# Weighted values of two attentions: which operand of the matmul is stationary, and the output transposed

## What was changed

In both attentions the weighted values take the values as the stationary operand and the transposed probabilities as the moving one. Each head writes its own group of output columns of the array, so that its result lies in its own partitions of the bank: 32 partitions for each of four heads in the cross attention, 64 for each of two heads in the local one. The bank then holds the output transposed, and the transposes "To" fall away. In their place the reciprocals are spread over all 512 columns by VectorE and transposed by TensorE ("Ti"), ScalarE copies them to SBUF, and VectorE scales the bank by them into oT; ScalarE and VectorE then split oT. The local attention works on a pair of heads every second step, with four buffers for the transposed probabilities. The last step of the cross attention goes from 26 to 28, that of the local one from 40 to 41. The local stage has the same scaling and splitting as the cross attention, with steps of its own.

```diff
--- before.py
+++ after.py
@@ -101,14 +101,15 @@
 
 
 
-    ORDER = [(1, "C0'"), (1, "C1'"), (3, "K0'"), (5, "V0'"), (9, "Th0'"), (10, "Th1'"), (10, "To0"),
-             (12, "Th2'"), (13, "Th3'"), (14, "o0"), (15, "To1"), (15, "q0'"), (17, "o1"), (18, "To2"),
-             (19, "q1'"), (19, "q2'"), (21, "To3"), (22, "o2"), (22, "o3"), (24, "q3'")]
+    ORDER = [(1, "C0'"), (1, "C1'"), (3, "K0'"), (5, "V0'"), (8, "Ti0"), (9, "Th0'"), (10, "Th1'"),
+             (12, "Th2'"), (12, "Ti1"), (13, "Th3'"), (14, "o0"), (15, "q0'"), (16, "Ti2"), (18, "o1"),
+             (19, "q1'"), (20, "Ti3"), (21, "q2'"), (22, "o2"), (24, "q3'"), (26, "o3")]
...
-    LAST_STEP = 26
+    LAST_STEP = 28
     STATS_STEP, NORMALISE_STEP = 4, 8
-    RESULT_STEP = {17: 0, 20: 1, 23: 2, 26: 3}
+    INVERT_STEP, SCALE_STEP = {7: 0, 11: 1, 15: 2, 19: 3}, {10: 0, 14: 1, 18: 2, 22: 3}
+    SPLIT_STEP, RESULT_STEP = {11: 0, 15: 1, 19: 2, 23: 3}, {17: 0, 21: 1, 25: 2, 28: 3}
@@ -331,13 +333,13 @@
                         f = slice(j * P, (j + 1) * P)
                         mm = matmul3(pe, out[:, :], w_hi[:, 0, k, f], w_lo[:, 0, k, f], hT_hi[:, k, :], hT_lo[:, k, :],
                                      k == 0, k == K - 1)
-                elif kind == "To":
-                    pe.wait_ge(o_done, n * J + (j + 3))
+                elif kind == "Ti":
+                    pe.wait_ge(inverse_done, n * J + (j + 1))
                     for k in range(K):
-                        mm = pe.transpose(out[:, k * P:(k + 1) * P], o[:, j % 2, k * P:(k + 1) * P], ident[:, :])
+                        mm = pe.transpose(out[:, k * P:(k + 1) * P], inverse[:, j % 2, k * P:(k + 1) * P], ident[:, :])
                 else:
                     pe.wait_ge(w_lo_done, 2)
                     t = slice(j * P, (j + 1) * P)
                     for k in range(K):
                         mm = matmul3(pe, out[:, :], oT_hi[:, k, t], oT_lo[:, k, t], w_hi[:, 1, k, :], w_lo[:, 1, k, :],
@@ -364,11 +366,12 @@
             def weighted_values(n, p, i):
                 q, m = i // K, i % K
                 if m == 0:
-                    pe.wait_ge(o_done, n * J + (q + 1))
+                    pe.wait_ge(oT_done, n * J + (q + 1))
                 pe.wait_ge(probT_done, n * ITEMS + (i + 1))
                 for h in range(F):
                     f = slice(m * P + h * DH, m * P + (h + 1) * DH)
-                    mm = pe.matmul(o_bank[q % 2][:, f], probT[0:L, i % 2, h, :], v[0:L, p, f], start=True, stop=True)
+                    mm = pe.matmul(o_bank[q % 2][h * DH:(h + 1) * DH, m * P:(m + 1) * P], v[0:L, p, f],
+                                   probT[0:L, i % 2, h, :], start=True, stop=True)
                 if m == K - 1:
                     mm.then_inc(o_sum_done, 1)
 
...
@@ -408,8 +410,15 @@
                        .then_inc(gen_free[g % 2], 1)
                 elif kind == "q":
                     act.activation(qT[:, p, j, :], src[:, :], ACT.Identity, bias=bq_col[:, j:j + 1]).then_inc(gen_free[g % 2], 1)
-                elif kind == "To":
-                    act.activation(oT_hi[:, :, tile], by_group, ACT.Copy).then_inc(oT_hi_done, 1)
+                elif kind == "Ti":
+                    act.wait_ge(oT_done, n * J + (j + 1))
+                    act.activation(inverseT[:, j % 2, :], src[:, :], ACT.Copy).then_inc(gen_free[g % 2], 1)
+
+            def split(n, q):
+
+                act.wait_ge(oT_done, n * J + (q + 3))
+                act.activation(oT_hi[:, :, q * P:(q + 1) * P], oT[:, q % 2, :].rearrange("p (k t) -> p k t", k=K), ACT.Copy)\
+                   .then_inc(oT_hi_done, 1)
 
@@ -511,15 +517,25 @@
                 dve.wait_ge(prob_done, n * ITEMS + (i + 3))
                 dve.tensor_reduce(total[:, q % 2, m * F:(m + 1) * F], prob[:, i % 4, :, :], AX.X, ALU.add).then_inc(total_done, 1)
 
-            def finished(n, q):
+            def inverted(n, q):
 
                 dve.wait_ge(total_done, n * ITEMS + (K * (q + 1) + 4))
-                dve.reciprocal(inverse[:, q % 2, :], total[:, q % 2, :]).then_inc(inverse_done, 1)
-                dve.wait_ge(inverse_done, n * J + (q + 1))
+                dve.reciprocal(inverse[:, q % 2, :].rearrange("p (h d) -> p h d", d=DH),
+                               total[:, q % 2, :].unsqueeze(2).to_broadcast([P, HEADS, DH])).then_inc(inverse_done, 1)
+
+            def scaled(n, q, after):
+
                 dve.wait_ge(o_sum_done, n * J + (q + 1))
-                dve.tensor_tensor(o[:, q % 2, :].rearrange("p (h d) -> p h d", d=DH),
-                                  o_bank[q % 2][:, :].rearrange("p (h d) -> p h d", d=DH),
-                                  inverse[:, q % 2, :].unsqueeze(2).to_broadcast([P, HEADS, DH]), ALU.mult).then_inc(o_done, 1)
+                wait_read(dve, n, f"Ti{q}", after)
+                dve.wait_ge(oT_lo_done, n * J + (q + 1))
+                dve.tensor_tensor(oT[:, q % 2, :], o_bank[q % 2][:, :], inverseT[:, q % 2, :], ALU.mult).then_inc(oT_done, 1)
+
+            def split(n, q):
+
+                tile = slice(q * P, (q + 1) * P)
+                dve.wait_ge(oT_hi_done, n * J + (q + 1))
+                dve.tensor_tensor(oT_lo[:, :, tile], oT[:, q % 2, :].rearrange("p (k t) -> p k t", k=K),
+                                  oT_hi[:, :, tile].bitcast(FP32), ALU.subtract).then_inc(oT_lo_done, 1)
 
...
@@ -584,10 +605,10 @@
 
 
     ORDER = [(0, "Tq1"), (0, "Tk1"), (1, "q2"), (3, "v2"), (5, "k2"), (7, "q3"), (9, "Tq2"), (9, "k3"),
-             (11, "Tk2"), (15, "To0"), (17, "o0"), (17, "v3"), (18, "Tq3"), (18, "Tk3"), (22, "To1"),
-             (24, "Th0'"), (24, "o1"), (24, "Th1'"), (24, "Th2'"), (26, "Th3'"), (26, "q0'"), (28, "k0'"),
-             (30, "To2"), (31, "q1'"), (32, "o2"), (33, "Tq0'"), (33, "v0'"), (34, "Tk0'"), (37, "k1'"),
-             (38, "To3"), (38, "v1'"), (40, "o3")]
+             (11, "Tk2"), (12, "Ti0"), (15, "v3"), (17, "o0"), (18, "Tq3"), (18, "Tk3"), (20, "Ti1"),
+             (24, "Th0'"), (25, "o1"), (25, "Th1'"), (25, "Th2'"), (26, "Th3'"), (26, "q0'"), (28, "k0'"),
+             (28, "Ti2"), (31, "q1'"), (33, "o2"), (33, "Tq0'"), (33, "v0'"), (34, "Tk0'"), (36, "Ti3"),
+             (37, "k1'"), (38, "v1'"), (41, "o3")]
     AHEAD_OF_LOOP = ["Th0", "Th1", "Th2", "Th3", "q0", "k0", "q1", "k1", "v0", "v1", "Tq0", "Tk0"]
     LAST_STEP = ORDER[-1][0]
@@ -840,32 +860,37 @@
 
             def transposed_probs(n, i):
                 pe.wait_ge(prob_done, n * ITEMS + (i + 3))
+                pe.wait_ge(probT_done[i % 2], n * (ITEMS // 2) + (i // 2 + 1))
                 for b in range(keys_of[i // HEADS] // P):
                     mm = pe.transpose(t_bank[i % 2][:, b * P:(b + 1) * P], prob[:, i % 4, b * P:(b + 1) * P], ident[:, :])
                 mm.then_inc(t_done, 1)
 
             def weighted_values(n, i):
-                q, h = i // HEADS, i % HEADS
-                if h == 0:
+
+                q, m = i // HEADS, i % HEADS // 2
+                if m == 0:
                     if q < 2:
                         wait_read_before(pe, n, f"v{q}")
                     else:
                         wait_read(pe, n, f"v{q}")
-                    pe.wait_ge(o_done, n * J + (q + 1))
-                pe.wait_ge(probT_done[i % 2], n * (ITEMS // 2) + (i // 2 + 1))
+                    pe.wait_ge(oT_done, n * J + (q + 1))
+                for e in range(2):
+                    pe.wait_ge(probT_done[e], n * (ITEMS // 2) + (i // 2 + 2))
                 blocks = keys_of[q] // P
                 for b in range(blocks):
-                    mm = pe.matmul(o_bank[q % 2][:, h * DH:(h + 1) * DH], probT[:, i % 2, b * P:(b + 1) * P],
-                                   v[:, q + 1 - blocks + b, h * DH:(h + 1) * DH], start=(b == 0), stop=(b == blocks - 1))
-                if h == HEADS - 1:
+                    for e in range(2):
+                        mm = pe.matmul(o_bank[q % 2][e * DH:(e + 1) * DH, m * P:(m + 1) * P],
+                                       v[:, q + 1 - blocks + b, (2 * m + e) * DH:(2 * m + e + 1) * DH],
+                                       probT[:, (i + e) % 4, b * P:(b + 1) * P], start=(b == 0), stop=(b == blocks - 1))
+                if m == K - 1:
                     mm.then_inc(o_sum_done, 1)
 
             def step(n, p, after):
                 for t in range(LAST_STEP + 1):
                     if t < ITEMS:
                         scores(n, t)
-                    if LAG_PV <= t < ITEMS + LAG_PV:
-                        weighted_values(n, t - LAG_PV)
+                    if LAG_PV < t <= ITEMS + LAG_PV and (t - LAG_PV) % 2 == 1:
+                        weighted_values(n, t - LAG_PV - 1)
                     if LAG_T <= t < ITEMS + LAG_T:
                         transposed_probs(n, t - LAG_T)
                     for g, label in groups(t, after):
...
+            def scaled(n, q, after):
+
                 dve.wait_ge(o_sum_done, n * J + (q + 1))
```

(92 more changed lines are left out.)

10 lines of the change are left out of this document (1 added, 9 removed).

## What the kernel has to compute

```python
# cross attention: 16 heads of 32, 77 keys with a padding mask
sim = einsum('bhqd,bhkd->bhqk', q, k) / sqrt(32); sim = where(mask, min, sim)
x = x + einsum('bhqk,bhkd->bhqd', softmax(sim), v).reshape(B, 512, 512) @ W_O + b_O
# two layers: 8 heads of 64; a query sees itself and the 256 tokens before it
q, k = rotary_xpos(l2norm(q) * qs, l2norm(k) * ksc)
attn = softmax(where(mask, -max, einsum('bhwid,bhwjd->bhwij', bq, bk)))
x = x + einsum('bhwij,bhwjd->bhwid', attn, bv).reshape(b, n, 512) @ wo
x = x + mlp(x)          # not touched by the change
```

## Where the time went without the edit

| what | value |
|---|---|
| time, median of 3 (lowest, highest) | 4025.1 us (4013.68, 4033.96) |
| span of the profiled execution | 4029.3 us |
| TensorE busy, whole span | 3799.2 us (94%) |
| VectorE, ScalarE, GpSimd busy | 1837.4, 1226.5, 864.7 us |
| TensorE busy of 0 to 660 us (cross attention) | 611.34 us |
| TensorE busy of 660 to 1510 us (first local attention) | 816.53 us, VectorE 456.46, ScalarE 375.70 |
| matmul records of the local weighted values (L858) | 2304, 356.0 us |
| matmul records of the cross weighted values (L371) | 1024, 144.9 us |

### One profiled run, no edit

How to read it: one execution, slowest core, us unless ns; L and a number is a source line. 1 busy time by engine, 2 the same in 40 slices (tenths; PEclk the granted TensorE clock), 3 DMA queues, 4 the chain that set the end, 5 groups by cost and what they waited for, 6 DMA issues and landing times. The chain is left out here.

```text
span 4029.3 us, 53273 instructions
## 1 busy us (share of the span) xinstructions
PE 3799.2 (94%) x18464; PEld 2888.4 (72%) x18464; DVE 1837.4 (46%) x4210; ACT 1226.5 (30%) x2660; POOL 864.7 (21%) x750
## 2 busy tenths in 40 slices
PE   7999997999999996999999979999999879999998
PEld 5777775777767774777777757676777567777776
DVE  5565554555555553433333245455555443333332
ACT  2232322444444441111111134444444311111111
POOL 1111103333333334100000043233333260000000
PEclk9998987999999997999999989999999989999999
DMA  2101102000000003100000020000000031111111
GB/s 76 64 33 36 62 22 90 22 12 19 22 20 22 22 11 112 38 27 27 27 27 27 11 80 22 22 22 22 21 12 19 31 101 27 27 27 27 27 28 20
DMA packets 105970, 137.10 MB, mean 34 GB/s; under 512 B 21994, under 2 KB 50650, under 8 KB 105708
## 3 DMA queue, kind: packets, MB, share of 16 engines
q1 hardware_dynamic: 101100, 125.29, 9.4%
q0 software_dynamic: 4608, 8.39, 1.4%
HBM read 83.33 MB, written 50.33 MB: 33 GB/s over the span
## 5 line engine op out<-in xcount | busy, mean ns | idle before, releaser
L19 PE MATMUL up_mlp<-hT_hi_mlp,w_hi_mlp 128*128 128x512 f32 (+1 forms) x1408 | 562.1, 399 | 15.3 <-DVE hT_lo_mlp L1337 11.6
L20 PE MATMUL up_mlp<-hT_lo_mlp,w_hi_mlp 128*128 128x512 f32 (+1 forms) x1408 | 559.6, 397 | 0.0
L21 PE MATMUL up_mlp<-hT_hi_mlp,w_lo_mlp 128*128 128x512 f32 (+1 forms) x1408 | 559.3, 397 | 0.0
L1345 DVE SCALAR_TENSOR_TENSOR u_mlp<-up_mlp,b_col_mlp,gelu_mlp 128x512 f32<-128x512 f32 (+1 forms) x176 | 132.1, 751 | 882.7 <-ACT gelu_mlp L1288 882.7
L911 ACT ACTIVATE prob_att<-score_att,minus_top_att,rnorm_att 128x384 f32<-128x384 f32 (+2 forms) x512 | 319.6, 624 | 407.8 <-DVE minus_top_att L987 403.3
L858 PEld LDWEIGHTS o_bank_att<-v_att,probT_att 128*128 128x128 f32 x2304 | 297.9, 190 | 192.0 <-issue 172.6
L1288 ACT ACTIVATE gelu_mlp<-up_mlp,b_col_mlp 128x512 f32<-128x512 f32 (+1 forms) x176 | 120.9, 687 | 1023.8 <-PE up_mlp L21 1023.8
L984 DVE CUSTOM_DVE_ANT_0 score_att<-s_bank_att,mask_att 128x384 f32<-128x384 f32 (+2 forms) x512 | 231.7, 453 | 410.8 <-PE s_bank_att L838 374.7
L838 PE MATMUL s_bank_att<-kT_att,qT_att 64*128 64x384 f32 (+2 forms) x1024 | 376.9, 456 | 5.5 <-ACT kT_att L901 2.2
L858 PE MATMUL o_bank_att<-v_att,probT_att 128*128 128x64 f32 x2304 | 356.0, 282 | 0.1
L19 PE MATMUL gen_att<-w_hi_att,hT_hi_att 128*128 128x512 f32 x768 | 323.7, 421 | 32.0 <-ACT raw_att L896 11.3
(11 more groups left out here) (149 smaller groups left out, 6340.2 us busy)
## 6 DMA issues: line engine op xcount, KB each, us to landing
z_att<-z SPq DMA_DIRECT2D x16, 1024.0 KB, 5.6
y<-z_att SPq DMA_DIRECT2D x64, 256.0 KB, 2.0
y_mlp<-y SPq DMA_DIRECT2D x16, 1024.0 KB
w_raw_mlp<-in_L_ffn_w_dram SPq DMA_DIRECT2D x60, 256.0 KB, 3.5
x_cross<-in_x_dram SPq DMA_DIRECT2D x8, 1024.0 KB, 5.7
out_dram<-x_cross SPq DMA_DIRECT2D x32, 256.0 KB, 2.1
z<-z_cross SPq DMA_DIRECT2D x32, 256.0 KB, 2.0
z<-y_mlp SPq DMA_DIRECT2D x32, 256.0 KB, 2.2
```

The lines of the kernel that those rows point to most:

```text
L19: pe.matmul(out, lhs_hi, rhs_hi, start=first, stop=False)
L20: pe.matmul(out, lhs_hi, rhs_lo, start=False, stop=False)
L21: return pe.matmul(out, lhs_lo, rhs_hi, start=False, stop=last)
L1345: dve.scalar_tensor_tensor(out=u[0:r, :], in0=bank[pair_of(p, place(c, last))][0:r, :], scalar=b1_col[0:r, 0, c:c + 1], in1=gelu[0:r, :], ...
```

## Timing with the edit

Change in run time: +3.2%.

The changed kernel takes 4152.7 us (4148.4 to 4162.5), the kernel before 4020.0 us beside it: a ratio of 1.0316, 95% interval 1.0282 to 1.0349. It is slower by 3.2%, some 130 us; the forecast was 3930 us.

What follows compares the result with a forecast made beforehand. TensorE was taken to bound both attentions. Savings of 70, 16 and 36 us, put at 120 us, less some 25 us given back to the softmax, led to 3930 us, range 3830 to 4060.

Steps and rivals of the forecast that it cites:

- TensorE bounds both attentions, so its time is what counts: TensorE is busy for 816.5 of the first local attention's 850 us and 611.3 of the cross attention's 660.
- Column groups run side by side: Weighted values: passes in different column groups overlap as row groups do, where scores of one or two heads take 0.42 us.
- The sum for it, 120 us: Local pairs: 70 us saved with three key blocks, 16 with two; cross steps, 0.91 to about 0.63 us, save 36.
- The 0.1 us in it for changing the array's mode: Local pair with three key blocks: 0.1 us added to about 0.75, so 0.55 to 0.6 saved from 1.44.
- The transposes are exchanged one for one, and the splits run on engines with idle time: Both attentions: new transposes replace the old in equal number, and splits use idle engine time; no size in us given.
- VectorE is half idle, so more work there is free: Both attentions: VectorE and ScalarE are about half idle, so TensorE's time from line to line counts; no cost given.
- Some 25 us are given back where steps become too short for the softmax: Steps shortened by the change become too short for the softmax behind them, giving back some 25 us.
- The strongest way to be slower: column groups don't overlap: Weighted values: 3328 passes pay some 0.09 us more each, about 4320 us; loads hidden, about 4050; slower overall 0.17.

## Afterwards

### Why the prediction was wrong

The forecast was 3930 us, faster by 2.3%; the changed kernel is slower by 3.2%. **The main cause is the reciprocals, spread over 512 columns by computing them 512 times: one takes 3.34 us on VectorE instead of 0.19 or 0.24, 96 times in all.** With narrow reciprocals spread by a copy, and all else as changed, the kernel took 4027.2 us, 125 us less, level with the kernel before. With only the wide reciprocal put into the kernel before it took 4428.6 us. The column groups took some 120 us of work off TensorE, as forecast. That gain was lost a second time, to the new order of the work: with narrow reciprocals and some of that work put earlier the kernel took 3923.2 us. So of the 223 us by which the forecast missed, 126 are the wide reciprocals and 104 the order.

- *TensorE bounds both attentions, so its time is what counts.* True of the kernel before, not of the changed one: TensorE has less work there, but waits 173 us for VectorE in five places that had cost it 21 before.
- *Column groups run side by side.* Right. Twelve passes of a pair of heads take 0.81 us; with neighbouring heads put into one column group they take 1.45 us and the kernel 155 us more. The Trainium skill (TensorEngine Tiling (Array Packing), When to Use Tiling) names this very recipe, swapping the two operands and tiling the columns where the moving side has at most 64 columns; the trace agrees, with 1.8 times in the local and 2.5 times in the cross attention (0.91 to 0.36 us).
- *The sum for it, 120 us: 86 in the two local attentions, 36 in the cross attention.* Right in size for TensorE's work, though the cross step was put at 0.63 us and took 0.36. The 0.1 us in it for changing the array's mode came from no row of the kernel before; in the changed kernel a projection matmul of 512 columns takes 0.33 us to the next line when weighted values follow it, 0.23 in the kernel before. Where the time came back was not foreseen: in the kernel of 3923.2 us the cross attention is 78 us shorter than before, helped by a granted clock of 0.96 against 0.91, and each local attention only some 16. That this kernel lands 7 us from the forecast is in part luck.
- *The transposes are exchanged one for one, and the splits run on engines with idle time.* This is the step that failed. The new transposes do cost what the old ones did (39.3 and 38.4 us busy in the local attentions), but the sum has no term for the operation that feeds them. It is in the diff as one line with a broadcast: the output of the reciprocal grows from 8 or 16 columns to 512, and 96 of them at 3.34 us are 321 us of VectorE. The trace before had only the narrow ones, but their two sizes, 194 ns for 8 columns and 243 for 16, give 6.1 ns a column and an estimate of 3.28 us for 512. The Trainium skill (VectorE: DVE Perf Modes, First, the fixed hardware budget) says that a reciprocal divides iteratively with a repeat count of 8; the runs show what a column costs, 6.2 ns from 16 to 512 columns, and not the repeats. The scaling, an ordinary operation of 512 columns, takes 0.69 us.
- *VectorE is half idle, so more work there is free.* Wrong. It is busy for 51% of the span after, but it works in order, and each step's softmax passes through it. A wide reciprocal of a constant, put behind the narrow ones and written into a tile that nobody reads, cost 173 us.
- *Some 25 us are given back where steps become too short for the softmax.* Too small, and the wrong place. With narrow reciprocals the changed order still lost 104 us. In the local attention the splits of the last two query tiles came late in the programs of ScalarE and VectorE, the last one behind the next sequence's values, and TensorE waited 63 us for them. In the cross attention the last output projection came last, TensorE then stood still at the sequence's end, and the granted clock of the stage was 0.87 (0.91 before). Both put right, without changing any computation, the kernel took 3923.2 us, 2.6% below the one before.
- *The strongest way to be slower: column groups don't overlap.* The wrong way was named. It was slower with column groups that do.

The account, in differences of medians: 102 us gained by the column groups in an order that suits them, 104 us lost by the order, 125 us lost by the wide reciprocals; together 127 us more. They are steps from one run to the next and so add up by construction; the changed kernel itself was 133 us above the kernel before beside it. The parts are not independent, since the same wide reciprocal cost 405 us in the kernel before. There it came right ahead of the scaling and the transposes of the output, and those waited for it.

Another reading of the traces gives the same picture. TensorE's busy time times the mean granted clock of the span, a rough measure of its work at full speed, is 3659 us before (3799.2 x 0.963), 3538 after (3760.4 x 0.941), and 3531 with narrow reciprocals and the better order (3663.1 x 0.964). So some 120 us of work did go, in the changed kernel too. But TensorE's idle time went from 230 to 386 us, and the time lost to the lower clock (busy time less this product, as rough) from 140 to 222 us.

What stays open: how much of the local gain GpSimd still holds. With the earlier splits the first local attention takes 860.6 us, only 16 less than before, and 53.7 us of waits for GpSimd's rotated queries and keys stand in it and its twin (29.2 before). A faster rotation was not tried. Open, too, is why the cross attention was granted 0.96 in the end and 0.91 before, with three waits for the scores in both: the order and the column groups differ between the two at once.

### What to carry to other kernels

Read the diff for the size of every operand on every engine, not only on the one that limits: a broadcast moved from the input of a cheap operation into an expensive one multiplies it. Where a trace has an operation in two sizes, work out from them what the new size will take. Compute on the few numbers and spread the result by a copy. And when the limiting engine gets faster, follow the chain at the end of each tile in the program order of every engine: what was hidden behind its work, a split queued behind an unrelated copy or a last projection with nothing after it, becomes its wait.

### What the runs showed of the hardware

- A reciprocal of 512 fp32 columns takes 3.34 us on VectorE, of 16 columns 0.24 and of 8 0.19 us, some 6 ns for each column more. A copy that broadcasts 8 or 16 numbers to 512 columns took 0.43 us in the cross and 0.61 us (mean) in the local attention.
- Matmuls with fp32 operands run side by side in column groups: eight passes with 32 stationary and 128 moving columns in 0.36 us, 0.045 us each (in the trace with narrow reciprocals the four heads' first passes start within 20 ns of each other), against 0.124 us for the same passes with neighbours in one column group and 0.114 us for a pass with 128 stationary and 32 moving columns.
- Waits came before many drops of the clock, and not before all. With narrow reciprocals TensorE waited 2.41 us for the last tile's split, and behind the first four matmuls after the wait the distance from one to the next went from 0.23 to 0.43 us. At a sequence's end in the cross attention it waited 1.29 and, five lines of the timeline on, 3.17 us; the granted clock had been 1.00 (2.4 GHz) from 140 to 190 us, was 0.55 from 190 to 200 us and 0.59 from 200 to 210 us, so mostly at the lower level of 1.2 GHz, and 1.00 again from 210 us. The stage's mean was 0.87 with such waits at seven ends and 0.96 with three of them. But in the kernel before TensorE ran without a gap from 505 to 517 us, on scores, weighted values, transposes and projections of the cross attention, and the granted clock then fell from 1.00 to 0.50 (windows, busy time of the engines with TensorE first, granted clock third from the end):

```profile
505.00:517.00 12.00, 12.00 (x67) 7.55 (x65) 10.05 (x25) 3.99 (x8) 1.22 (x2) 1.00 0.00 1
517.00:530.50 13.50, 13.50 (x52) 10.22 (x51) 7.99 (x17) 4.44 (x9) 4.93 (x4) 0.50 0.00 0
530.50:545.00 14.50, 14.50 (x97) 11.76 (x98) 9.66 (x23) 5.19 (x11) 0.64 (x2) 1.00 0.05 19
```
